# First attention: weight loads as rows, first key chunk written directly, second context chunk transposed in a score bank

### Which function is being tuned?

```python
Q = jnp.einsum('bsd,hdk->bhsk', query, Wq) + bq[None, :, None, :]
K = jnp.einsum('bsd,hdk->bhsk', key, Wk) + bk[None, :, None, :]
V = jnp.einsum('bsd,hdk->bhsk', value, Wv) + bv[None, :, None, :]
scores = jnp.einsum('bhqk,bhsk->bhqs', Q, K) * SCALE
scores = jnp.where(mask[:, None, :, :] == 0, MASK_FILL, scores)
soft = jax.nn.softmax(scores, axis=2)          # over the queries
out = jnp.einsum('bhqs,bhsv->bhqv', soft, V)
concat = out.transpose(0, 2, 1, 3).reshape(query.shape[0], query.shape[1], -1)
return concat @ Wo.T + bo
```

### What does the change do?

Wk, Wq and Wv are loaded as they lie in memory, 16 rows of 1024 elements, and turned by eight small TensorE transposes each; ScalarE copies them into place. The biases are turned in the same way. Key chunk 0 of group 0 is projected with weights repeated four times (`kd`), so that its four copies come out of one matmul: ScalarE writes the high part into all rows of `k_op`, VectorE subtracts in the rows of copies 1 and 3, and no DMA is needed for this chunk. The ordinary projection of chunk 0, which the other groups need, moves to unit 8. The mask chunk 0 and context chunk 1 are transposed into score banks, not into the two shared banks, and copied by ScalarE. The projection of key chunk 1 moves from unit 0 into the lead-in. The mask load is cut in three, and mask chunks 2 and 3 are converted by GpSimd in four pieces each. Dummy matmuls (`warm`) are put at several places of the lead-in. Semaphores are added to match.

```diff
-    K0_PLACED = tuple((c,) for c in range(NC))
-    lead_in = [("ctxT", 0, 0), ("bias",), ("k", 0, 0), ("q", 0, 0), ("mask", 0, 0), ("ctxT", 0, 1)]
+    K0_DIRECT = (0,)
+    K0_PLACED = tuple((c,) for c in range(len(K0_DIRECT), NC))
+    lead_in = [("ctxT", 0, 0), ("kd", 0, 0), ("q", 0, 0), ("k", 0, 1)]
     at = {u: [] for u in range(UNITS)}
     def place(job, b, u):
         at[b * U + u].append(job)
-    for u, job in ((0, ("k", 0, 1)), (1, ("mask", 0, 1)), (2, ("v", 0, 0)), (3, ("ctxT", 0, 2)), (4, ("v", 0, 1)),
-                   (5, ("k", 0, 2)), (6, ("mask", 0, 2)), (6, ("ctxT", 0, 3)), (7, ("k", 0, 3)), (8, ("q", 0, 1)),
+    for u, job in ((0, ("mask", 0, 1)), (1, ("v", 0, 0)), (2, ("ctxT", 0, 2)), (3, ("k", 0, 2)), (4, ("v", 0, 1)),
+                   (5, ("ctxT", 0, 3)), (6, ("mask", 0, 2)), (7, ("k", 0, 3)), (8, ("k", 0, 0)), (8, ("q", 0, 1)),
                    (9, ("v", 0, 2)), (10, ("mask", 0, 3)), (11, ("v", 0, 3))):
         place(job, 0, u)
...
+    def emptier(j):
+        return "act" if j[:2] == ("ctxT", 0) and j[2] > 1 else "kd" if j[0] == "kd" else "dve"
+    jobs = Jobs([(j, emptier(j)) for j in order], 2)
...
+    pool_fills = [(0, c, i) for c in range(2, NC) for i in range(FILL_PIECES)]
+    dve_fills = [(0, 0), (0, 1)] + [(1, c) for c in range(NC)]
+    pool_fill_at = {n: x for n, x in enumerate(pool_fills)}
+    dve_fill_at = {NT + 17 + 2 * c: (1, c) for c in range(NC)}
...
+        w_stage = [x[0:H, :, :].rearrange("h a b -> h (a b)") for x in e[2:5]]
+        mask_turned = score[SCORES - 1][:, :, :].rearrange("p h q -> p (h q)").bitcast(BF16)
+        ctx1_turned = score[2][:, :, :].rearrange("p h q -> p (h q)")
+        bias_turned = score[3][:, :, :].rearrange("p h q -> p (h q)")[:, 0:G + 2]
...
+            def load_w(i, w):
+                sp.dma_start(w_stage[i], w.rearrange("h d k -> h (d k)")).then_inc(s_w_in[i], 16)
             sp.dma_start(sh.resid[:, :, :], a["x"].rearrange("b (q p) d -> p (b q) d", p=P)).then_inc(s_x, 16)
+            load_w(1, Wk)
+            load_w(0, Wq)
             load_ctx(0)
-            with nc.allow_non_contiguous_dma(reason="narrow weights, once"):
-                sp.dma_start(w_in[:, 1, :, :], Wk.rearrange("h d k -> d h k")).then_inc(s_wk, 16)
-                sp.dma_start(w_in[:, 0, :, :], Wq.rearrange("h d k -> d h k")).then_inc(s_wq, 16)
-                sp.dma_start(bq_in[:, :], bq.rearrange("(g h) k -> g (h k)", g=G)).then_inc(s_b, 16)
-                sp.dma_start(bk_col[:, :], bk.rearrange("h (k o) -> (h k) o", o=1)).then_inc(s_b, 16)
+            load_w(2, Wv)
+            sp.dma_start(bq_in[:, :], bq.rearrange("(g h) k -> g (h k)", g=G)).then_inc(s_b, 16)
+            sp.dma_start(bk_in[:, :], bk.rearrange("(o h) k -> o (h k)", o=1)).then_inc(s_b, 16)
             load_mask(0, slice(0, BANK), s_mask_head)
             load_ctx_rest(0)
-            with nc.allow_non_contiguous_dma(reason="narrow weights, once"):
-                sp.dma_start(w_in[:, 2, :, :], Wv.rearrange("h d k -> d h k")).then_inc(s_wv, 16)
-                sp.dma_start(bv_all[:, :], bv.rearrange("(o h) k -> o (h k)", o=1).to_broadcast([P, P])).then_inc(s_wv, 16)
-            load_mask(0, slice(BANK, SK), s_mask)
+            load_mask(0, slice(BANK, 2 * BANK), s_mask_second)
+            sp.dma_start(bv_all[:, :], bv.rearrange("(o h) k -> o (h k)", o=1).to_broadcast([P, P])).then_inc(s_bv, 16)
+            load_mask(0, slice(2 * BANK, SK), s_mask)
...
+            wait_emptied(sp, ("k", 0, 0))
             for g in range(1, G):
                 place_k(0, g, 0, SK, s_k[g])
...
+            def fill_piece(b, c, i):
+                s0, r = CH[c]
+                lo, hi = r * i // FILL_PIECES, r * (i + 1) // FILL_PIECES
+                s0, r = s0 + lo, hi - lo
+                pool.wait_ge(s_mask, 16)
+                nc.gpsimd.tensor_scalar(fill[:, :, s0:s0 + r], mask_i[:, :, s0:s0 + r], 0.0, MASK_FILL,
+                                        ALU.is_equal, ALU.mult).then_inc(s_fill["pool"], 1)
...
+                if n in pool_fill_at:
+                    fill_piece(*pool_fill_at[n])
...
+                elif j[0] == "kd":
+                    _, b, c = j
+                    s0, r = CH[c]
+                    wait_ctxT(pe, b, c)
+                    pe.wait_ge(s_wk_first, 1)
+                    mm = nc.tensor.matmul(bk_[:, 0:r], wk_rows[:, :, :].rearrange("d c w -> d (c w)"),
...
+                if b == g == 0 and t in [4 * c for c in K0_DIRECT]:
+                    pe.wait_ge(s_kd, t // 4 + 1)
+                    wait_emptied(pe, ("kd", 0, t // 4))
...
+            def turn_w(i):
+                pe.wait_ge(s_w_in[i], 16)
+                rows = w_stage[i].rearrange("h (d k) -> h k d", k=DK)
+                for k in range(DK):
+                    mm = nc.tensor.transpose(w_turned[i][:, k * H:(k + 1) * H], rows[:, k, :], sh.ident[0:H, 0:H])
+                mm.then_inc(s_w_turned[i], 1)
+            def turn_biases():
+                pe.wait_ge(s_b_rows, 2)
+                nc.tensor.transpose(bias_turned[:, 0:G], bq_rows[:, :, :].rearrange("g c w -> g (c w)"), sh.ident[0:G, 0:G])
+                nc.tensor.transpose(bias_turned[:, G:G + 1], bk_rows[:, :, :].rearrange("g c w -> g (c w)"),
+                                    sh.ident[0:1, 0:1])
+                nc.tensor.transpose(bias_turned[:, G + 1:G + 2], bk_in[:, :], sh.ident[0:1, 0:1]).then_inc(s_b_turned, 1)
+            def warm(n):
+                keep_warm(nc, attn_acc[:, 1, 0:P], sh.ident_bf[:, :], sh.ident_bf[:, :], n)
+            turn_w(1)
+            turn_w(0)
+            warm(4)
             job(lead_in[0])
-            keep_warm(nc, attn_acc[:, 0, 0:P], sh.ident_bf[:, :], sh.ident_bf[:, :], 8)
+            turn_biases()
+            warm(6)
             ln.tensor(pe)
-            for j in lead_in[1:]:
+            for j in lead_in[1:-1]:
                 job(j)
-            keep_warm(nc, attn_acc[:, 0, 0:P], sh.ident_bf[:, :], sh.ident_bf[:, :], 22)
+            wait_filled_in(pe, 0, 0)
+            for t in range(TB):
+                for q in range(QT):
+                    mm = nc.tensor.transpose(mask_turned[:, t * SQ + q * P:t * SQ + (q + 1) * P],
+                                             fill[:, q, t * P:(t + 1) * P], sh.ident_bf[:, :])
+            mm.then_inc(s_mask0, 1)
+            pe.wait_ge(s_ctx, 16 * CTX_DMAS)
+            for t in range(TB, 2 * TB):
+                mm = nc.tensor.transpose(ctx1_turned[:, (t - TB) * P:(t - TB + 1) * P], ctx_rows[:, t, :], sh.ident[:, :])
+            mm.then_inc(s_ctx1, 1)
+            warm(14)
+            job(lead_in[-1])
+            warm(4)
+            for i in range(2):
+                pe.wait_ge(s_w[i], 1)
+            pe.wait_ge(s_b_cols, 1)
+            wait_ctxT(pe, 0, 1)
             for n in range(AHEAD):
                 scores(n)
+            turn_w(2)
...
+            def repeat_group0(dst, i, scale, s):
+                act.wait_ge(s_w_turned[i], 1)
+                src = w_turned[i].rearrange("d (k h) -> d h k", k=DK)[:, 0:HG, :]
+                nc.scalar.activation(dst.rearrange("d c (h k) -> d c h k", h=HG),
+                                     src.unsqueeze(1).to_broadcast([D, CP, HG, DK]), ACT.Copy, scale=scale).then_inc(s, 1)
+            def place_w(i):
+                act.wait_ge(s_w_turned[i], 1)
+                nc.scalar.activation(w_in[:, i, :, :], w_turned[i].rearrange("d (k h) -> d h k", k=DK),
+                                     ACT.Copy).then_inc(s_w[i], 1)
             def empty(j):
-                if j in hi_by["act"]:
+                if j[0] == "kd":
+                    s0, r = CH[j[2]]
                     act.wait_ge(s_filled, jobs.filled(j))
-                    if j[0] == "q":
-                        wait_emptied(act, ("bias",))
-                    else:
-                        act.wait_ge(s_b, 32)
+                    act.wait_ge(s_b_cols, 1)
+                    nc.scalar.activation(k_op[0][:, s0:s0 + r], bank[jobs.bank(j)][:, 0:r], ACT.Identity,
+                                         bias=bk_rep).then_inc(s_kd_hi, 1)
...
+            repeat_group0(wk_rows[:, :, :], 1, 1.0, s_wk_first)
+            repeat_group0(wq_rows[:, 0, :, :], 0, 0.125, s_wq_first)
+            place_w(1)
+            place_w(0)
+            for j in lead_in[:-1]:
                 empty(j)
+            act.wait_ge(s_mask0, 1)
+            nc.scalar.activation(fillT[:, 0:TB, :], mask_turned.rearrange("p (t q) -> p t q", q=SQ),
+                                 ACT.Copy).then_inc(s_mask0_copied, 1)
+            act.wait_ge(s_ctx1, 1)
+            nc.scalar.activation(ctxT[0][:, BANK:2 * BANK], ctx1_turned, ACT.Copy).then_inc(s_ctx1_copied, 1)
+            empty(lead_in[-1])
             for n in range(UNITS):
+                if n == 1:
+                    place_w(2)
...
+                elif j[0] == "kd":
+                    s0, r = CH[j[2]]
+                    dve.wait_ge(s_kd_hi, j[2] + 1)
```

(161 more changed lines are left out.)

### What does the profiler show before the change?

How to read it: one execution, slowest core, us unless ns; L and a number is a source line. 1 busy time by engine, 2 the same in 40 slices (tenths; PEclk the granted TensorE clock), 3 DMA queues, 4 the chain that set the end, 5 groups by cost and what they waited for, 6 DMA issues and landing times. The chain is left out here.

```text
span 648.4 us, 15445 instructions; the slowest of 8 cores (644.0 to 648.4 us)
## 1 busy us (share of the span) xinstructions
PE 599.4 (92%) x5582; PEld 362.4 (56%) x5582; DVE 447.9 (69%) x1084; ACT 456.9 (70%) x1302; POOL 293.2 (45%) x437
## 2 busy tenths in 40 slices
PE   5679999899999979769999999999999999999867
PEld 3334323353233345437777767777777777777635
DVE  3378999798888855556765767665767676676366
ACT  2288999898999965356767857675667676776434
POOL 2102214244344610166575664748667667643124
PEclk9799999999999999879999999999999999999999
DMA  6325841010000000100000001000000000000000
GB/s 111 82 51 106 267 89 27 2 27 2 2 2 2 1 3 0 38 0 3 2 2 1 3 1 35 2 2 1 3 2 1 22 22 2 3 2 2 2 1 17
DMA packets 25729, 15.21 MB, mean 23 GB/s; under 512 B 14387, under 2 KB 23477, under 8 KB 25526
## 3 DMA queue, kind: packets, MB, share of 16 engines
q1 hardware_dynamic: 25654, 14.22, 9.2%
HBM read 10.67 MB, written 0.26 MB: 17 GB/s over the span
## 5 line engine op out<-in xcount | busy, mean ns | idle before, releaser
L814 ACT ACTIVATE a_e<-a_score,a_neg_max 128x256 f32<-128x256 f32 (+1 forms) x416 | 189.3, 621 | 17.7 <-DVE a_neg_max L912 17.5
L1705 DVE TENSOR_SCALAR_CACHE_REDUCE a_e<-a_score,mask_fill 128x577 f32<-128x577 f32 (+1 forms) x128 | 131.7, 1047 | 47.8 <-PE a_score L1488 47.8
L912 DVE TENSOR_REDUCE a_neg_max<-a_score 128x2 f32<-128x512 f32 (+1 forms) x208 | 132.6, 677 | 34.0 <-PE a_score L711 33.5
L1649 POOL TENSOR_SCALAR a_e<-a_e,a_recip 128x1601 f32<-128x1601 f32 x64 | 102.1, 1608 | 118.3 <-DVE a_recip L1717 118.3
L814 ACT ACTIVATION_READ_ACCUMULATOR a_e<-a_score,a_neg_max 128x1 f32 (+1 forms) x416 | 131.2, 354 | 0.0
L1552 ACT ACTIVATE a_eT<-a_bank 128x512 f32<-128x512 f32 (+1 forms) x160 | 77.5, 533 | 43.5 <-PE a_bank L1452 43.4
L1559 ACT ACTIVATE a_e<-a_e,a_least 128x1601 f32<-128x1601 f32 x64 | 103.5, 1620 | 1.6 <-DVE a_least L1712 1.6
L1452 PE MATMUL a_bank<-ident,a_e 128*128 128x128 f32 (+1 forms) x832 | 99.3, 276 | 2.4 <-POOL a_e L1649 2.4
L1465 PE MATMUL a_bank<-a_eT,v 128*64 128x128 f32 (+1 forms) x1664 | 98.0, 274 | 0.7 <-DVE a_eT L1681 0.7
L1465 PEld LDWEIGHTS a_bank<-a_eT,v 128*64 128x64 f32 (+1 forms) x1664 | 90.2, 137 | 13.8 <-issue 12.7
L1452 PEld LDWEIGHTS a_bank<-ident,a_e 128*128 128x128 f32 (+1 forms) x832 | 89.6, 140 | 6.6 <-issue 3.1
(11 more groups left out here) (223 smaller groups left out, 678.3 us busy)
## 6 DMA issues: line engine op xcount, KB each, us to landing
a_k_op<-a_k_parts SPq DMA_DIRECT2D x28, 100.1 KB, 2.2
a_mask_i<-in_mask_BxSxS_ik SPq DMA_DIRECT2D x2, 1089.0 KB, 9.6
a_mask_i<-in_mask_BxSxS_ik SPq DMA_DIRECT2D x2, 512.0 KB, 7.1
a_ctx_rows<-in_ctx SPq DMA_DIRECT2D x2, 512.0 KB
a_wkv_in<-in_L_xattn_Wkv SPq DMA_DIRECT2D x1, 1024.0 KB
a_ctx_rows<-in_ctx SPq DMA_DIRECT2D x2, 256.0 KB, 4.1
a_wq_in<-in_L_xattn_Wq SPq DMA_DIRECT2D x1, 512.0 KB
a_w_e_in<-in_L_ffn_ew SPq DMA_DIRECT2D x1, 512.0 KB
```

The costliest lines, as they stand in the source:

```text
L814: ex = nc.scalar.activation(e[n % SLOTS][0:r, i, :], score[w % SCORES][0:r, i % 2, :], ACT.Exp, bias=neg_max[n % SLOTS][0:r, i:i + 1], acc ...
L912: nc.vector.tensor_reduce(neg_max[n % SLOTS][0:r, w % 2 * 2:w % 2 * 2 + 2], score[w % SCORES][0:r, :, :], AX.X, ALU.max, negate=True).then ...
L1649: nc.gpsimd.tensor_scalar(x, x, recip[u % SLOTS][:, 0:1], 1.0, ALU.mult, ALU.mult).then_inc(s_norm, 1)
L1705: nc.vector.tensor_scalar(e[u % SLOTS][:, w], taken(i, half), sh.mask_fill[:, b * QT + q:b * QT + q + 1], None, ALU.add, ALU.min, accum_ou ...
```

### What were the times without the change?

| what | us |
|---|---|
| median of 3 runs | 707.45 (649.95, 707.45, 722.13) |
| profiled execution | 650.21 |
| its span, slowest core (core 2) | 648.4 |
| spans of the 8 cores | 644.0 to 648.4 |
| busy in the span: PE, ACT, DVE, POOL | 599.4, 456.9, 447.9, 293.2 |

### What was predicted before the run?

The prediction took ScalarE to bound the running first attention, after a lead-in whose start the copies' DMA set. 8 us at the front plus 3 us behind it made 11 us off 650 us: 639 us, range 630 to 648.

### What happened to the run time?

The edit saved 1.1% of the run time.

The changed kernel takes 643.1 us (four runs, 642.68 to 643.80). The ratio is 0.9889, 95% interval [0.9876, 0.9902]: about 7 us, or 1.1%.

A forecast was written before the change was run, and what follows sets the result against it.

The forecast's parts named there:

- within 2%: Whole kernel: a time within 2% of the undisturbed 650 us, chance 0.64, against 0.33 faster and 0.03 slower.
- the two terms of the sum: First attention: 8 us gained at the first exponential, plus 3 us of ScalarE's later waits for maxima, summing to 11 us.
- Nothing in the lead-in is bound by arithmetic, and 8 us are gained at its front: Lead-in: first exponential at about 19 us instead of 27.32 us; the 8 us gained reach the end of a serial chain.
- The DMA of the copies sets the start: Lead-in: key chunk 0's four copies, issued from 16.69 us, hold back the scores, which start almost nine microseconds later.
- Of the other 4.5 us I expect 3 back: Behind the start, to 66 us: ScalarE waits 4.5 us for maxima; 3 return as chunk 1 is projected in the lead-in.
- The stalls simply move: Rival: stalls move to key chunks 1 to 3, group 1 and unit 13, lead-in lengthens; near 650 us; no separate chance.
- The clock stays up: First units: the clock, 0.62 before, stays up, part of the reason for expecting 3 us back.

### Why was the prediction right in direction and too high in size?

Forecast were 639 us in a range of 630 to 648 us, a gain of 11 us; measured were 643.1 us, a gain of about 7 us (ratio 0.9889). The time lies in the range, and within 2% was called the likeliest outcome. Of the two terms of the sum, 8 us at the front came and 3 us behind it did not: 1 us was lost there instead.

**The main cause of the outcome** is the form in which the three weights are loaded. Loaded as 16 contiguous rows they no longer fill the queue with 32-byte pieces, and the mask and the context behind them come earlier: in the first 30 us there are 246 packets under 512 bytes instead of 6,390, for the same 3.14 MB. With only the weights put back to the narrow form, at their old places in the queue, the kernel took 647.0 us instead of 643.1 us, so 3.9 us of the gain are theirs (0.9949 to 0.9889 of the time before); with key chunk 0 carried by DMA in both it is 0.9966 to 0.9891, 4.9 us (0.0075 of 650). With both the narrow weights and the DMA put back, the other parts of the change gain 2.2 us; with the 4.9 us that is the whole 7 us, and writing key chunk 0 directly adds nothing to the time.

**"Nothing in the lead-in is bound by arithmetic, and 8 us are gained at its front": right in size.** The first exponential came at 19.52 us instead of 27.32 us, and the end of the first attention moved with it (the last unit 7.02 us earlier).

**"The DMA of the copies sets the start": right as to the last wait, too large in size.** The forecast read the nine microseconds between the issue of the copies and the first score as the DMA's. With the copies back on DMA and the weights as rows, the latest core started at 21.95 us, 2.4 us later than with the chunk written directly (19.55 us). With narrow weights the same step costs 3.3 us (26.92 against 23.66 us). Other work of the lead-in ends only a few microseconds before the copies land, so only that overhang can be saved: TensorE waited 3.67 to 6.20 us for them over the eight cores with narrow weights, and 1.17 to 3.80 us with the weights as rows, when less stood in the queue. In the time the direct chunk gains nothing that can be measured: 643.1 us with it, 643.6 us without it. What it earns at the start it pays at unit 8.

**"Of the other 4.5 us I expect 3 back": this is the step that failed.** The lead did grow from 7.80 us to 10.10 us by unit 8, so 2.3 us came back. Then 3.27 us were lost in two units, so that 6.83 us were left, 1 us less than at the start. The direct chunk serves group 0 alone; the other groups need an ordinary projection of chunk 0, which was put at unit 8 beside the query projection, and the sum of the forecast put its cost there at nothing. With that projection left out and zeros in its place, units 8 to 10 took 4.42 us instead of 7.69 us and the kernel 640.4 us instead of 643.1 us. With key chunk 0 projected in the lead-in and carried by DMA, where nothing is left out and unit 8 has no such job, they took 4.42 us too. Without that job the kernel is 9.6 us ahead of the one before (650.0 us), near the 11 us of the forecast; the job takes 2.7 of them.

**"The stalls simply move": true in part.** The forecast expected the price, if any, from DMA at unit 13. It came at unit 10 and from a bank: two jobs in one unit share two banks, and VectorE frees them behind its maxima (TensorE idled 1.61 us on that bank, and ScalarE then 2.38 us). That the second job in the same unit matters, and not the job wherever it stands, is read from this one timeline; no run moved it. It took a third of the lead, not all of it.

**"The clock stays up": true on six of the eight cores.** There it was 1.00 in the first units (0.62 from 24 to 32 us in the profile before); on two it fell, to 0.81 and 0.91. The kernel puts dummy matmuls into the lead-in to hold the clock, but they are not what decides the time: without the 28 of them in the lead-in the clock was 0.83 from 16 to 24 us on the profiled core and the kernel took 642.6 us, no longer than with them.

### What carries over to other kernels?

When a small transfer lands late, look at what lies in the queues ahead of it before taking it off the path: here 6,144 pieces of 32 bytes cost 3.9 to 4.9 us of the time, and taking the copies that waited among them off the path gained nothing that could be measured. When a job is taken out of the lead-in, follow it to where it comes back: one more projection in a unit that already had one cost 3.3 us by unit 10 and 2.7 us of the time, over a third of what the whole change gained. When a conversion is put ahead of an engine's first work in the loop, ask when its input lands: with narrow weights VectorE waited up to 4.09 us for the second mask part before the first maxima. And compare the lead unit by unit, not only at the end; the loss shows only between units 8 and 10.

### What did the runs show that was not expected?

The cores of one execution do not start alike where a DMA ends the lead-in. The first exponential came at 24.16 to 27.32 us over the eight cores before the change; at 18.32 to 21.95 us with only key chunk 0 carried by DMA; and at 18.44 to 19.55 us with the direct chunk. With the direct chunk and narrow weights, where VectorE waits for the second mask part, it came at 20.07 to 23.66 us. The slowest core sets the time, so a DMA on the path costs what it costs on the unluckiest core.

A lower granted clock need not cost time. Without the dummies it was 0.79 to 0.89 from 16 to 24 us on six of the eight cores, and five of these took the same 19.8 us from unit 0 to unit 8 as the cores at 1.00; only one lost 1.3 us.
